# A mixture-of-experts kernel: expert weights stationary and copied per slot by transfers, slots written out

### Which function is being tuned?

```python
def reference(...):
    x = in_sequence                                   # (2, 2048, 128)
    x = x + layernorm(attn(layernorm(x), ...))        # linear attention with a metric, 16 heads
    x = x + layernorm(ffn(layernorm(x), ...))
    return x

def ffn(x, gate_w, beta, gate_proj_w, up_proj_w, down_proj_w, shared_gate_w, shared_up_w, shared_down_w):
    # E = 8 experts, H = 128, M = 256, K = 2
    xt = x.reshape(-1, 128)                           # 4096 rows
    logits = xt @ gate_w.T
    _, idx = top_k(logits + beta, 2)
    probs = sigmoid(take_along_axis(logits, idx))
    c = zeros((B, E)).at[arange(B)[:, None], idx].add(probs)
    g = einsum('bh,ehm->bem', xt, gate_proj_w)
    u = einsum('bh,ehm->bem', xt, up_proj_w)
    h = silu(g) * u
    eo = einsum('bem,emh->beh', h, down_proj_w)
    combined = einsum('beh,be->bh', eo, c)
    sh = silu(xt @ shared_gate_w[0]) * (xt @ shared_up_w[0])
    return combined + sh @ shared_down_w[0]
```

### What does the change do?

Gate, up and down weights of an expert now lie side by side in one tensor, 3 KB a partition. For every slot SyncE starts, beside the load of the rows, a second transfer that copies the slot's expert's 384 KB from there to one of 12 buffers (wcur), after all down weights are centred. TensorE holds the weights stationary and streams the 128 transposed rows in plain float32, in four products of 128 columns, so the hidden numbers come out transposed and the two transposes of hid, their copy by ScalarE, and the splitting of weights and rows go. TensorE's slots are all written out and use no registers. Three banks instead of two hold the gate and up products; the down product lags one slot instead of two. The slot tables, worked out by VectorE during the first slots before, are finished before its first slot.

```diff
--- before.py
+++ after.py
@@ -78,10 +78,10 @@
         yshT = sb("yshT", [P, DIRECT, G * P])
         h_last = sb("h_last", [P, STEPS - DIRECT, MC, G * P])
         ids = sb("ids", [P, TOPK, B, TPB], I32)
-        gu_f = sb("gu_f", [P, E + 1, 2 * M])
-        gu_hi = sb("gu_hi", [P, E, 2 * M], F32R)
-        gu_lo = sb("gu_lo", [P, E, 2 * M], F32R)
-        down = sb("down", [P, E + 1, MC, C])
+
+        weights_f = sb("weights_f", [P, E + 1, 2 * M + MC * C])
+        gu_f = weights_f[:, :, 0:2 * M]
+        down = weights_f[:, :, 2 * M:].rearrange("p e (a c) -> p e a c", a=MC)
         down_nmean = sb("down_nmean", [P, E + 1, MC])
 
         warm = sb("warm", [P, G * P], BF16)
@@ -189,12 +189,13 @@
         row_i = sb("row_i", [1, TURNS * UNROLL], I32)
 
         rowt = [sb(f"rowt{v}", [P, ROW]) for v in range(UNROLL)]
-        rh = [sb(f"rh{v}", [P, P], F32R) for v in range(4)]
-        rl = [sb(f"rl{v}", [P, P], F32R) for v in range(4)]
+
+        wcur = [sb(f"wcur{v}", [P, 2 * M + MC * C]) for v in range(UNROLL)]
+        dcur = [w[:, 2 * M:].rearrange("p (a c) -> p a c", a=MC) for w in wcur]
+        xTr = [sb(f"xTr{v}", [P, P]) for v in range(4)]
         work = sb("work", [P, 3, 2, M])
         sgate = [work[:, 0, v, :] for v in range(2)]
-        hid = [work[:, 1, v, :] for v in range(2)]
-        hidT = [work[:, 2, v, :].rearrange("p (a t) -> p a t", a=MC) for v in range(2)]
+        hid = [work[:, 1 + v // 2, v % 2, :] for v in range(4)]
 
         down_junk = work[:, 0, 0, :].rearrange("p (a c) -> p a c", a=MC)
         junk = [work[:, 1 + u].rearrange("p v (i c) -> p (v i) c", c=C) for u in range(2)]
@@ -226,8 +227,7 @@
         up_ps = [bank[5], bank[7]]
 
         rowT_ps = bank[0:2]
-        gu_ps = bank[4:6]
-        hidT_ps = [bank[6][:, 0:M], bank[2][:, 0:M]]
+        gu_ps = bank[4:7]
         y_ps = [bank[7][:, 0:C], bank[3][:, 0:C]]
 
         z_ps = bank + bank[0:1]
...
@@ -388,6 +383,7 @@
             sp.wait_ge(route_consts, 1)
             sp.dma_start(rows_d[EMPTY_REGION:EMPTY_REGION + P, :], empty_row[:]).then_inc(empty_out, 16)
 
+            of_slot = [sp.alloc_register(f"of_slot{v}") for v in range(UNROLL)]
             first_row = [sp.alloc_register(f"first_row{v}") for v in range(UNROLL)]
 
             def load(j, v):
@@ -396,12 +392,18 @@
                 row = sp.snap(first_row[v], min_val=0, max_val=EMPTY_REGION)
                 sp.dma_start(rowt[v][:, :], rows_d[bass.ds(row, P), :]).then_inc(row_in[v], 16)
 
+                e = sp.snap(of_slot[v], min_val=0, max_val=E - 1)
+                sp.dma_start(wcur[v][:], weights_f[:, bass.ds(e, 1), :].rearrange("p a m -> p (a m)")).then_inc(row_in[v], 16)
+
             def loads(j, n):
                 sp.reg_load(first_row[0:n], row_i[0:1, bass.ds(j * UNROLL, n)])
+                sp.reg_load(of_slot[0:n], exp_i[0:1, bass.ds(j * UNROLL, n)])
                 for v in range(n):
                     load(j, v)
 
 
+            sp.wait_ge(gu_in, 32)
+            sp.wait_ge(down_c, 2 * (E + 1))
             sp.wait_ge(early_tables, 1)
             for u in range(SRC):
                 sp.wait_ge(rows_out[u], SENT * len(range(u, EARLY, SRC)))
...
@@ -623,9 +626,6 @@
                 act.wait_ge(ysh_mm, i + 1)
                 nc.scalar.activation(yshT[:, i, :], ysh_ps[:, :], ACT.Copy).then_inc(ysh_done, 1)
 
-            def high(e):
-                nc.scalar.activation(gu_hi[:, e, :], gu_f[:, e, :], ACT.Copy).then_inc(gu_hi_done, 1)
-
             def centre_down(e, n):
 
                 for a in range(MC):
@@ -663,9 +663,7 @@
             act.wait_ge(shared_in, 48)
             centre_down(E, 0)
             gram_copy(1)
-            act.wait_ge(gu_in, 32)
             act.wait_ge(down_in, 16 * E)
-            high(0)
             centre_down(0, 1)
             for i in range(1, STEPS):
                 if i >= 2:
@@ -682,37 +680,29 @@
                     chain_copy(1, 1, T1)
                     chain_copy(1, 3, R_sb)
                     chain_copy(1, 4, A_sb)
-                high(i)
                 centre_down(i, i + 1)
             for i in range(STEPS - 2, STEPS):
                 for a in range(MC):
                     silu(i, a)
 
-            def row_high(j, v):
+            def row_copy(j, v):
                 r = j * UNROLL + v
                 act.wait_ge(rowT_tr, r + 1)
                 after(act, slot_mm, r - 3)
-                nc.scalar.activation(rh[v % 4][:], rowT_ps[v % 2][:, 0:P], ACT.Copy).then_inc(rh_done, 1)
+                nc.scalar.activation(xTr[v % 4][:], rowT_ps[v % 2][:, 0:P], ACT.Copy).then_inc(xTr_done, 1)
 
             def routed(j, v):
                 r = j * UNROLL + v
-                if not isinstance(r, int) or r < SLOTS:
-                    act.wait_ge(slot_mm, r + 1)
-                    after(act, slot_hid, r - 1)
-                    nc.scalar.activation(sgate[v % 2], gu_ps[v % 2][:, 0:M], ACT.Silu).then_inc(slot_silu, 1)
+                act.wait_ge(slot_mm, r + 1)
+                after(act, slot_hid, r - 1)
+                nc.scalar.activation(sgate[v % 2], gu_ps[v % 3][:, 0:M], ACT.Silu).then_inc(slot_silu, 1)
                 if not isinstance(r, int) or r + 2 < SLOTS:
-                    row_high(*unit_at(j, v + 2))
-                if not isinstance(r, int) or 1 <= r <= SLOTS:
-                    w = (v - 1) % 2
-                    act.wait_ge(hidT_tr, r)
-                    after(act, y_mm, r - 2)
-                    nc.scalar.activation(hidT[w].rearrange("p a t -> p (a t)"), hidT_ps[w],
-                                         ACT.Copy).then_inc(hidT_done, 1)
-
-            row_high(0, 0)
-            row_high(0, 1)
+                    row_copy(*unit_at(j, v + 2))
+
+            row_copy(0, 0)
+            row_copy(0, 1)
             ysh_copy(DIRECT - 1)
-            slots(routed, 1, act)
+            slots(routed, 0, act)
 
             for v in range(UNROLL):
                 act.wait_ge(res_out[v], 16 * uses(v))
@@ -870,11 +860,6 @@
             def hidden(i, a):
                 dve.wait_ge(silu_done, i * MC + a + 1)
                 nc.vector.tensor_tensor(hT[i][a], silT[a][:], up_ps[a][:, :], ALU.mult).then_inc(hid_done, 1)
-
-            def low(e):
-                dve.wait_ge(gu_hi_done, e + 1)
-                nc.vector.tensor_tensor(gu_lo[:, e, :], gu_f[:, e, :], gu_hi[:, e, :].bitcast(F32),
-                                        ALU.subtract).then_inc(gu_lo_done, 1)
 
             def early_counts():
 
@@ -983,7 +968,6 @@
                     variance2(i + 2)
                 if i == 1:
                     xnT_copy(6)
-                low(i - 1)
                 choose(i)
                 if i == 1:
                     xnT_copy(7)
@@ -998,41 +982,27 @@
                     early_ends()
                 if i == EARLY + 1:
                     early_rows()
-            for a in range(MC):
-                hidden(STEPS - 2, a)
             last_counts()
-            low(STEPS - 1)
-            for a in range(MC):
-                hidden(STEPS - 1, a)
-
-            def row_low(j, v):
-                dve.wait_ge(rh_done, j * UNROLL + v + 1)
-                nc.vector.tensor_tensor(rl[v % 4][:], rowT_ps[v % 2][:, 0:P], rh[v % 4][:].bitcast(F32),
-                                        ALU.subtract).then_inc(rl_done, 1)
+            for i in range(STEPS - 2, STEPS):
+                for a in range(MC):
+                    hidden(i, a)
+                    for n in ((0, 1), (2, 3), (4,), range(5, 12))[(i - STEPS + 2) * MC + a]:
+                        table_part(n)
 
             def routed(j, v):
                 r = j * UNROLL + v
                 if not isinstance(r, int) or r < SLOTS:
                     dve.wait_ge(slot_silu, r + 1)
-                    after(dve, hidT_tr, r - 1)
-                    nc.vector.tensor_tensor(hid[v % 2], sgate[v % 2], gu_ps[v % 2][:, M:2 * M],
+                    after(dve, y_mm, r - 3)
+                    nc.vector.tensor_tensor(hid[v % 4], sgate[v % 2], gu_ps[v % 3][:, M:2 * M],
                                             ALU.mult).then_inc(slot_hid, 1)
-                if not isinstance(r, int) or r + 2 < SLOTS:
-                    row_low(*unit_at(j, v + 2))
-                if not isinstance(r, int) or r >= 2:
-
-                    w = (v - 2) % UNROLL
-                    dve.wait_ge(y_mm, r - 1)
+                if not isinstance(r, int) or r >= 1:
+
+                    w = (v - 1) % UNROLL
+                    dve.wait_ge(y_mm, r)
                     nc.vector.tensor_scalar(eo[w][:], y_ps[w % 2], rowt[w][:, P + 1:P + 2], None,
                                             ALU.mult).then_inc(eo_done, 1)
-                if isinstance(j, int) and j == 0:
-                    for n in PARTS[v]:
-                        table_part(n)
-
-            PARTS = [(0,), (1, 2), (3, 4), (5,), (6,), (7,), (8, 9), (10,), (11,), (), (), ()]
-            row_low(0, 0)
-            row_low(0, 1)
-            slots(routed, 2, dve)
```

(96 more changed lines are left out.)

### Where does the old version spend its time?

The page is one execution under the profiler, slowest core; times in us unless marked ns, Lnnn a source line. Parts: engine busy times, 40 slices in busy tenths (PEclk is TensorE's granted clock), DMA queues, the critical chain, the costliest instruction groups (busy, mean ns, idle before and its releaser), DMA issues.

```text
span 263.3 us, 5819 instructions
## 1 busy us (share of the span) xinstructions
PE 232.1 (88%) x1253; PEld 166.8 (63%) x1254; DVE 164.2 (62%) x736; ACT 135.7 (52%) x502; POOL 171.4 (65%) x216
## 2 busy tenths in 40 slices
PE   8979766969899769896999999999999999989980
PEld 2857654435455234443888878888878878879340
DVE  4876975588486767752795565655655556531595
ACT  2956781555617514462555554555555545520771
POOL 7955568777878788777465765665666666670640
PEclk9997996899959977998999999999999999999996
DMA  6697011111111111533124242333332233115973
GB/s 169 183 346 196 0 41 42 51 33 51 41 54 44 51 39 43 131 117 114 33 75 111 75 101 66 95 79 81 82 90 72 74 83 92 41 33 181 394 263 121
DMA packets 28310, 26.26 MB, mean 100 GB/s; under 512 B 7014, under 2 KB 22259, under 8 KB 28288
## 3 DMA queue, kind: packets, MB, share of 16 engines
q1 hardware_dynamic: 22448, 15.38, 21.3%
q0 software_dynamic: 4320, 8.53, 9.9%
q10 hardware_dynamic: 1520, 2.10, 2.2%
HBM read 14.77 MB, written 11.68 MB: 100 GB/s over the span
## 4 chain that ended last, share of the span: by engine, by line
PE 60%; POOL 12%; DVE 10%; issue 7%; ACT 5%; DMA 3%; POOLq 1%; ACTq 0%; DVEq 0%
PE bank L1294 12%; POOL expert_rows L521 8%; PE bank L1272 7%; PE bank L1273 6%; PE bank L1274 6%; PE bank L1286 6%; PE bank L1201 5%; POOL rstd L513 3%; PE bank L1249 3%; PE bank L1213 3%; PE bank L1082 3%; DMA xnT<-expert_results 2%; PE bank L1174 2%; DVE X L1069 2%; PE bank L1110 2%
## 5 line engine op out<-in xcount | busy, mean ns | idle before, releaser
L540 POOL DMA_INDIRECT expert_results<-eo,rowt x71 | 69.4, 978 | 41.5 <-issue 28.6
L521 POOL DMA_INDIRECT expert_rows<-src,slot x64 | 63.3, 989 | 22.1 <-issue 16.8
L1018 DVE TENSOR_TENSOR work<-work,bank 128x256 f32<-128x256 f32 x71 | 29.9, 421 | 45.7 <-ACT work L702 45.5
L702 ACT ACTIVATE work<-bank 128x256 f32<-128x256 f32 x71 | 27.3, 384 | 52.2 <-PE bank L1274 52.2
L1294 PE MATMUL bank<-down,work 128*128 x284 | 44.0, 278 | 0.1
L1294 PEld LDWEIGHTS bank<-down,work 128*128 128x128 f32 x284 | 37.3, 191 | 1.1 <-issue 0.7
L1272 PE MATMUL bank<-gu_hi,rh 128*128 x71 | 34.7, 489 | 3.1 <-issue 2.5
L1201 PE MATMUL bank<-xT,gu_f 128*128 128x512 f32 x64 | 33.5, 654 | 0.0
L1273 PE MATMUL bank<-gu_lo,rh 128*128 x71 | 28.6, 403 | 0.0
L1274 PE MATMUL bank<-gu_hi,rl 128*128 x71 | 28.5, 401 | 0.0
L709 ACT ACTIVATE work<-bank 128x256 f32<-128x256 f32 x71 | 27.7, 390 | 1.4 <-PE bank L1286 1.1
(11 more groups left out here) (188 smaller groups left out, 427.5 us busy)
## 6 DMA issues: line engine op xcount, KB each, us to landing
rowt<-expert_rows SPq DMA_DIRECT2D x71, 66.0 KB, 1.9
X<-n_L_attn_in_sequence_bwc SPq DMA_DIRECT2D x8, 256.0 KB, 3.9
X<-expert_results SPq DMA_DIRECT2D x8, 256.0 KB, 6.8
xnT<-expert_results ACTq DMA_DIRECT2D x8, 256.0 KB, 7.4
out<-X SPq DMA_DIRECT2D x7, 256.0 KB, 2.7
expert_results<-eo,rowt POOLq DMA_INDIRECT x71, 2.3
gu_f<-in_L_ffn_gate_proj_w SPq DMA_DIRECT2D x1, 1024.0 KB, 7.5
gu_f<-in_L_ffn_up_proj_w SPq DMA_DIRECT2D x1, 1024.0 KB, 10.2
```

What stands on the lines that cost most here:

```text
L521: nc.gpsimd.indirect_dma_start(rows_d, bass.IndirectOffsetOnAxis(ap=slot[i % SRC][:, n // TOPK, n % TOPK:n % TOPK + 1], axis=0), src[i % S ...
L540: nc.gpsimd.indirect_dma_start(res_d, bass.IndirectOffsetOnAxis(ap=rowt[v][:, P:P + 1].bitcast(U32), axis=0), eo[v][:], None, bounds_check ...
L702: nc.scalar.activation(sgate[v % 2], gu_ps[v % 2][:, 0:M], ACT.Silu).then_inc(slot_silu, 1)
L1018: nc.vector.tensor_tensor(hid[v % 2], sgate[v % 2], gu_ps[v % 2][:, M:2 * M], ALU.mult).then_inc(slot_hid, 1)
```

### How long did it take before?

| | |
|---|---|
| time, median of 3 | 267.7 us (264.88 to 268.07) |
| the profiled execution: time, span | 265.22 us, 263.3 us |
| PE busy | 232.1 us (88%) |
| PEld busy | 166.8 us (63%) |
| DVE, ACT, POOL busy | 164.2, 135.7, 171.4 us |
| moved by DMA | 26.26 MB |
| chain that ended last | PE 60%, POOL 12%, DVE 10%, issue 7%, ACT 5%, DMA 3% |

### Did it help?

Slower: a run takes 4.3% more time than it did.

The changed kernel takes 278.43 us where the kernel before takes 266.89 us (medians of ten); the ratio is 1.043 (1.039 to 1.047). It is slower by about 11.5 us.

A forecast was written before the change was run, and what follows sets the result against it. TensorE was taken to bound the slot stage. 267.7 us less 6.5 (about 5 from slots, 1 at the entry, 0.5 from splitting copies), with about 1 us of waits on late weights, gave 262 us, range 255 to 274.

The forecast's parts named there:

- TensorE's time a slot: Slot stage: three 512-column products and two transposes leave TensorE, eight 128-column passes come; 1.42 us a slot instead of 1.48.
- the 5 us that was written: Slot stage: total TensorE gain over 71 slots, including 0.03 us a slot for register work between blocks that leaves.
- The rate of the copies: Slot stage: 384 KB more a slot at 362 GB/s, about 1.0 us; 1.4 to 1.5 us a slot with today's transfers.
- level with TensorE: Slot stage: all transfers, 1.4 to 1.5 us a slot, take about as long as TensorE's work.
- The rival named for a loss: Slot stage: on-chip copies run under 362 GB/s, 1.65 us a slot in all; transfers set the pace, about 274 us; slower 0.25.
- It should just hide: Slot stage: the added weight copies hide beside TensorE's work, with about a microsecond of waits on late weights.
- The entry: Before the first slot: TensorE's register loads go, some 3 us of tables on VectorE come ahead; net gain 1 us.
- The head start of 6 us: Entry: weight loads begin when the down weights are centred, which gives the copies some 6 us ahead of TensorE.

### Why was the prediction wrong?

262 us was forecast, 5.7 us under the 267.7 us that the kernel before was then taken to need; it became 278.43 us, 11.5 us above its 266.89 us.

**The main cause.** The added transfers leave the 16 transfer engines hardly any room: with all of them moving and TensorE never waiting, all 16 were busy all the time, a share of 1.00. And SyncE, which starts them, does not keep these engines fed. A turn is a block of 12 slots. Two transfers a slot and two register loads a turn take SyncE 19.8 us a turn (18.9 us with a third of the bytes), against the 17.4 us that TensorE takes for it, and at the entry the first turn's 24 transfers stand ahead of the padding writes that the second turn must wait for. The evidence: with every one of the 384 KB a slot still copied, but issued by ScalarE from the eleventh slot on, and with the first row loads and the padding writes moved forward, the kernel took 263.62 us where the changed kernel took 277.19 us on the same chip. Without any copies and the register loads for them it took 255.23 us (the kernel before took 266.1 us and 264.67 us on the two chips).

**TensorE's time a slot: the number near, its working wrong.** 1.42 us was forecast against 1.48 us before; 1.44 to 1.45 us was measured. But the forecast's own terms do not give 1.42: 1.48 less 0.79 us for the three 512-column products and 0.21 us for the two transposes, plus 0.8 us for eight 128-column passes, is 1.28 us. The eight passes took 0.89 us from start to start of the next group and the four passes of the down product 0.44 us instead of 0.37, with 0.11 us for the transpose of the rows. That the forecast came near was luck. So was the total of this part: 0.09 us a slot over 71 slots is 6.4 us, and not the 5 us that was written. With the copies left out altogether the 71 slots ran at 1.46 us on average, against 1.55 before, 6.1 us for the stage. All told that kernel took 9.4 us less than the kernel before, where 6.5 us were forecast before any waits.

**The rate of the copies: near by a rounding.** The forecast put a copy at about 1.0 us of all 16 transfer engines, from another queue's 362 GB/s, and the whole traffic at 1.4 to 1.5 us a slot, "level with TensorE". At 362 GB/s 384 KB take 1.09 us, and with the 0.45 us of the traffic before that is 1.54 us, more than the 1.42 us that TensorE was given; redone, the sum did not say that the copies hide. Measured, 27.9 MB more took 69.9 us, 0.98 us a slot or 400 GB/s. The rival named for a loss, copies under that rate at 1.65 us a slot, gave 274 us, nearer to the time and with the wrong mechanism: in the run with both rearrangements the engines moved 357 GB/s at a share of 1.00 from 140 to 180 us and TensorE did not wait. The Trainium skill ("DMA: Bandwidth & Descriptors", Where 436 GB/s comes from) has a ceiling of 435 GB/s for copies within SBUF and about 358 where HBM is one side; here both kinds were mixed, and 357 GB/s is what the trace shows.

**"It should just hide": the step that failed.** The sum compared transfer time (1.4 to 1.5 us a slot) with TensorE time and put the issuing at nothing. Its price was in the trace of the kernel before, where twelve row loads took SyncE 6.13 us, 0.51 us each:

```profile
106.20 6.13 SPq L397 DMA_DIRECT2D rowt<-expert_rows  x12
```

In the changed kernel an issue of rows takes about 0.45 us and one of weights 0.49 us at least, with register moves and the rest 1.24 to 1.30 us a slot, and between turns 3.2 us pass in which SyncE starts nothing, 1.57 and 0.80 us of them the two loads of 12 registers. Together that is 1.24 us and a twelfth of 3.2 us, 1.5 us a slot, above TensorE's 1.45 us at SyncE's best pace. In the 3 us behind such a gap the transfer engines stood at a share of 0.39, after 1.01 in the 3 us before it.

The Trainium skill says in "DMA: Bandwidth & Descriptors" (Issuing engines are not separate DMA queues) that starting transfers on several engines only saves the sequencer's time, "which is usually small relative to the DMA itself". The first half agrees: a full share was worth 354 GB/s with all copies issued by SyncE (319 GB/s at 0.90) and 357 GB/s with two issuing engines. The second does not hold here: 0.49 us of issue, 1.24 us with its row load and register moves, stand beside a copy of 0.98 us, and the measurement decides.

**The bytes still have a part, behind the issuing.** With a third of the bytes and all the issues the ratio to the kernel before fell from 1.040 to 1.011, about 7.5 us, although TensorE still waited at the turns. The two profiles split it: the first slot's product starts at 121.40 us instead of 123.82, 2.4 us earlier, and from there to the last slot's it is 115.1 us instead of 120.8, 5.7 us less, with turns 0.9 us closer (18.9 us). The readings that go with it: at full bytes the weight issues reach 2.3 us instead of 1.9 at worst (median 0.54 instead of 0.49), a copy lands 3.5 us after its issue instead of 2.1, and a turn's first register load takes 1.45 us in the median instead of 0.95. How much each of these adds was not measured.

**The entry: right in one part, missed in the other.** A net gain of 1 us was forecast from the register work that left TensorE and the tables that came to VectorE. Without the copies the slots began at 119.78 us, against 122.31 us before, 2.5 us earlier; equal code differs by up to 1.8 us there from one execution to the next. The head start of 6 us that the forecast gave the copies was there for the first one, which went at 116.00 us where the first product started at 123.82 us, but not for the second turn's. The first transfers waited for the last centred down weights (centred at 113.45 us) and went at 115.46 us, where the row loads had gone at 106.20 us before; the first turn's 24 issues lasted until 132.7 us; the eight padding writes had to follow and land; and the second turn's first copy went at 142.63 us, when TensorE was already waiting. It waited 6.05 us, and its granted clock was 0.83 of full speed in that stretch of 20 us. Mending only this order gave 272.76 us (ratio 1.030, against 1.040), with shorter waits in every later turn. Issuing by ScalarE alone gave 272.47 us (1.027), since the second turn's wait remained and grew to 7.8 us. Only both gave 0.991.

**Left open.** The run with both is about 7 us above the run without copies once the chips' 1.5 us are taken off, so the copies are not wholly hidden. The two profiles put 6.8 us of it between the first and the last slot's product (108.98 us against 102.14). Of these 3.6 us are the one long wait in the first turn, for a copy that was issued behind the eight padding writes; 0.9 us are waits for rows; the granted clock was 0.77 and 0.66 from 128 to 131 and from 131 to 134 us, around the end of the long wait, which takes a part that was not priced. An order with that copy ahead of the padding writes was not tried. Moving the copies to ScalarE also moved them to another queue and replaced the register load of 12 numbers by one a slot; no run separates these from the issuing. That a single queue can't fill the engines is not it: with all copies on SyncE's queue they stood at a share of 1.01 and 373 GB/s from 158 to 161 us.

### What carries over to other kernels?

Where a change adds a transfer per piece of work, put three rates side by side, not two: the compute engine's, the transfer engines', and the issuing engine's, which is the issues with their waits and register moves, plus the register loads of a turn divided by its pieces. Where the transfer engines have no slack, as here with a share of 1.00 when nothing waits, every gap in the issuing comes back as a wait. Then walk the issuing engine's queue in order at the entry: what stands behind the new transfers, and who waits for it. Where the chain of waits after the change is led by an issuing queue and the transfer share falls in the gaps between its issues, give some of the issues to another engine and mend the order; one of the two alone may show little.

### What did the runs show of the hardware?

- An issue of a 128-partition copy took SyncE 0.49 us at least whether it carried 1 KB or 3 KB a partition, and ScalarE as long with 3 KB. The longest took 2.3 us with 3 KB a partition and 1.9 us with 1 KB.
- A load of 12 registers took SyncE 0.75 to 0.96 us at the entry of the slots and up to 2.36 us in the full stage; a load of one register took ScalarE 0.27 us at least and 0.43 to 0.63 us in the median. The Trainium skill ("DMA: Bandwidth & Descriptors", Latency and other measured facts) has a floor of about 600 ns for such a load; the loads of 12 lie above it and some of those of one below it, so the measurement decides.
- With copies within SBUF, row loads and scattered stores together, the 16 engines sustained 357 to 358 GB/s at a share of 1.00 over 40 us, from two hardware queues and the software queue. With SyncE's queue as the only one for copies and row loads they reached 373 to 383 GB/s at a share of 1.01 to 1.02, over 3 us at a time.
